# Queues, stores and early order of a DLRM tower kernel: W1, MLP weights and small rows' stores on Scalar's queue, chunk 0 stored in two steps, loads on two semaphores

### Which function is being tuned?

```python
e = jnp.stack([tbl_0[ids[:, 0]], tbl_1[ids[:, 1]], ...], axis=1)       # 1024 x 39 x 16
...
for W in (W0, W1):                                                      # 128 x 39*39, 128 x 128*39
    inter = (x[:, :, None, :] * x_emb[:, None, :, :]).reshape(B, last * F, D)
    x = jnp.einsum('bid,hi->bhd', inter, W)
    outs.append(x.sum(axis=-1))
z = jnp.concatenate(outs, axis=-1)
h = jnp.concatenate([z, dense_ctx], axis=1)
h = jnp.maximum(h @ W_top1 + b_top1, 0.0)
h = jnp.maximum(h @ W_top2 + b_top2, 0.0)
y = h @ W_top3
```

### Which lines change?

Nothing that is computed changes. The loads of a chunk are counted on two semaphores, front (8 transfers) and back (3): VectorE's first product and TensorE's `spread` wait for front alone, the second product for back. Chunk 0's first six gathers have a semaphore of their own and are stored before the other four. Stores run one chunk ahead of loads from chunk 1 on. W1 goes from SyncE (two pieces, ahead of chunk 0) to Scalar's queue (eight pieces, two after each copy of `x1` in chunks 0 to 3); the MLP weights follow after the copy of chunk 4; `store_small` goes to Scalar's queue. The id spreads of the lookups get four more PSUM banks and run ahead of the dense products. One-hot buffers go from 4 to 6; `w0_other` takes the place of one `pairs` buffer.

```diff
-STORES_AHEAD = range(2, 24)
-W1_PIECES = 2
+STORES_AHEAD = range(1, 24)
+W1_PIECES = 8
...
-HOTS = 4
+HOTS = 6
...
-LOADS = (
+FRONT = (
     (0, CIRCLE, 0, 2, CIRCLE_AT + A[0], A[1] - A[0]),
-    (0, CIRCLE, 2, 2, CIRCLE_AT + A[2], A[3] - A[2]),
     REPEATED,
     (CIRCLE, CIRCLE, 1, 2, CIRCLE_AT + C[0], C[1] - C[0]),
-    (CIRCLE, CIRCLE, 3, 1, CIRCLE_AT + C[2], 0),
     (2 * CIRCLE, CIRCLE, 0, 2, CIRCLE_AT + B[0], B[1] - B[0]),
-    (2 * CIRCLE, CIRCLE, 2, 2, CIRCLE_AT + B[2], B[3] - B[2]),
...
-SHARED_LOADS = 6
+BACK = (
+    (0, CIRCLE, 2, 2, CIRCLE_AT + A[2], A[3] - A[2]),
+    (CIRCLE, CIRCLE, 3, 1, CIRCLE_AT + C[2], 0),
+    (2 * CIRCLE, CIRCLE, 2, 2, CIRCLE_AT + B[2], B[3] - B[2]),
+)
...
+        w0_other = pairs[:, 1, 0:2, :].rearrange("p a (b h) -> p (a b) h", h=H)[:, 0:GROUPS, :]
...
-        ids_ps = [x1_ps[:, 0:512], x1_ps[:, 512:1024]]
+        early_ps = [x1_ps[:, 0:512], x1_ps[:, 512:1024]] + [gram_ps[r][:] for r in range(BANKS)]
+        ids_ps = [early_ps[n if n < len(early_ps) else n % 2] for n in range(ALL_GROUPS)]
...
             def store(c):
-                e = c % EMB_SLOTS
-                sp.wait_ge(*gathers_before[c])
-                for lo, hi, row in ((0, gathers[c], 0), (1, 1 + AGAIN, AGAIN_AT)):
...
+                if c == 0:
+                    sp.wait_ge(first_gathered, 16 * FIRST_PART)
+                    store_part(c, 0, FIRST_PART, 0)
+                    store_part(c, 1, 1 + AGAIN, AGAIN_AT)
+                    sp.wait_ge(*gathers_before[c])
+                    store_part(c, FIRST_PART, gathers[c], FIRST_PART * PACK)
+                else:
+                    sp.wait_ge(*gathers_before[c])
+                    store_part(c, 0, gathers[c], 0)
+                    store_part(c, 1, 1 + AGAIN, AGAIN_AT)
...
-                load_parts(sp, c, parts)
...
+                if c == 0:
+                    load_parts(sp, c, FRONT[0:SHARED], front_loaded)
+                    load_parts(sp, c, BACK[0:1], back_loaded)
+                else:
+                    load_parts(sp, c, FRONT, front_loaded)
+                    load_parts(sp, c, BACK, back_loaded)
...
-            for n in range(W1_PIECES):
-                load_w1(n)
...
-                if h is not None and c == FIRST_HOT + h * CHUNKS:
-                    store_small(h)
-                load(c, LOADS[0:SHARED_LOADS] if c == 0 else LOADS)
-                if c == CHUNKS:
-                    for dst, src in ((wt1_sb[:], wt1), (wt2_sb[:], wt2), (b2_sb[:], b2), (wt3_sb[:], wt3)):
-                        sp.dma_start(dst, src).then_inc(mlp_loaded, 16)
+                load(c)
...
-            act.wait_ge(*stored_before[0])
-            load_parts(act, 0, LOADS[SHARED_LOADS:])
-            for n in range(6, ALL_GROUPS):
-                copy_ids(n)
+            share_load()
+            store_small(0)
             for c in range(ALL):
                 k, s = divmod(c, CHUNKS)
+                if c == 3:
+                    store_small(1)
+                if c == 7:
+                    store_small(2)
...
                 copy_x1(c)
+                if c < W1_PIECES // 2:
+                    load_w1(2 * c)
+                    load_w1(2 * c + 1)
+                if c == W1_PIECES // 2:
+                    load_mlp()
...
                 if n == 0:
-                    dve.wait_ge(*loads_before[c])
+                    dve.wait_ge(*front_before[c])
+                    if c == 1:
+                        dve.wait_ge(w0_ready, 1)
                     if c >= 2:
                         dve.wait_ge(x1_done, c - 1)
+                if n == 1:
+                    dve.wait_ge(*back_before[c])
...
-            diagonal(0)
             for n in range(3):
                 multiply(0, n)
+            diagonal(0)
...
             def spread(c):
-                pe.wait_ge(*loads_before[c])
+                pe.wait_ge(*front_before[c])
...
-            for n in range(4):
+            for n in range(8):
                 spread_ids(n)
+            small_group(0)
+            spread_ids(8)
+            spread_ids(9)
+            small_group(1)
             pe.wait_ge(dense_loaded, 16 * 7)
             dense_products(0)
-            small_group(0)
-            spread_ids(4)
-            spread_ids(5)
-            small_group(1)
+            spread_ids(10)
+            spread_ids(11)
+            small_group(2)
             dense_products(1)
-            small_group(2)
-            spread_ids(6)
-            spread_ids(7)
             small_group(3)
-            for n in range(8, ALL_GROUPS):
-                spread_ids(n)
```

More of the change, by code:

```diff
@@ L49 @@
 AGAIN = 5
+FIRST_PART = 1 + AGAIN
 S_ROWS = AGAIN_AT + AGAIN * PACK
@@ L56 @@
 SIXTH = CIRCLE // 6
+SHARED = 4
 REPEATED = (CIRCLE, CIRCLE, 0, 1, 0, 0)
-LOADS = (
+FRONT = (
     (0, CIRCLE, 0, 2, CIRCLE_AT + A[0], A[1] - A[0]),
-    (0, CIRCLE, 2, 2, CIRCLE_AT + A[2], A[3] - A[2]),
     REPEATED,
     (CIRCLE, CIRCLE, 1, 2, CIRCLE_AT + C[0], C[1] - C[0]),
-    (CIRCLE, CIRCLE, 3, 1, CIRCLE_AT + C[2], 0),
     (2 * CIRCLE, CIRCLE, 0, 2, CIRCLE_AT + B[0], B[1] - B[0]),
-    (2 * CIRCLE, CIRCLE, 2, 2, CIRCLE_AT + B[2], B[3] - B[2]),
     (TAIL, SIXTH, 0, 4, CIRCLE_AT, SIXTH),
@@ L137, in build @@
         w0 = sb("w0", [P, GROUPS, H])
-        w0_other = sb("w0_other", [P, GROUPS, H])
         ws = sb("ws", [P, H])
@@ L200, in build @@
         small_loaded = [sem(f"small_loaded{n}") for n in range(EARLY_GROUPS)]
-        small_split = sem("small_split")
-        small_rested = sem("small_rested")
+        small_split = [sem("small_split0"), sem("small_split1")]
+        small_rested = [sem("small_rested0"), sem("small_rested1")]
         hot_done = sem("hot_done")
@@ L207, in build @@
         gathered = [sem(f"gathered{e}") for e in range(EMB_SLOTS)]
+        first_gathered = sem("first_gathered")
         stored = [sem("stored0"), sem("stored1")]
-        loaded = [sem(f"loaded{s}") for s in range(SLOTS)]
+        front_loaded = [sem(f"front_loaded{s}") for s in range(SLOTS)]
+        back_loaded = [sem(f"back_loaded{s}") for s in range(SLOTS)]
         w0_ready = sem("w0_ready")
@@ L232, in build, with load_parts @@
         out_stored = sem("out_stored")
-        loads_before = {c: (loaded[c % SLOTS], 16 * len(LOADS) * (c // SLOTS + 1)) for c in range(ALL)}
+        front_before = {c: (front_loaded[c % SLOTS], 16 * len(FRONT) * (c // SLOTS + 1)) for c in range(ALL)}
+        back_before = {c: (back_loaded[c % SLOTS], 16 * len(BACK) * (c // SLOTS + 1)) for c in range(ALL)}
         gathers = {c: GATHERS if span_of(c) is None else GATHERS - LOOKED_UP[span_of(c)] // PACK for c in range(ALL)}
-        gathers_before = {c: (gathered[c % EMB_SLOTS], 16 * sum(gathers[x] for x in range(c % EMB_SLOTS, c + 1, EMB_SLOTS)))
+        counted = {c: gathers[c] - (FIRST_PART if c == 0 else 0) for c in range(ALL)}
+        gathers_before = {c: (gathered[c % EMB_SLOTS], 16 * sum(counted[x] for x in range(c % EMB_SLOTS, c + 1, EMB_SLOTS)))
                           for c in range(ALL)}
-        stored_before = [(stored[c % 2], 16 * STORES * (c // 2 + 1)) for c in range(ALL)]
+        stored_before = [(stored[c % 2], 16 * (STORES * (c // 2 + 1) + (c % 2 == 0))) for c in range(ALL)]
         block = ctx.enter_context(nc.Block())
-        def load_parts(eng, c, parts):
+        def load_parts(eng, c, parts, done):
             slot, at = c % SLOTS, c * S_ROWS * COLS
@@ L253, in load_parts, with store_part, load @@
                     steps = [[0, CIRCLE // LAST], [COLS, LAST], [1, COLS]]
-                eng.dma_start(dst, bass.AP(scratch.tensor, at + row * COLS, steps)).then_inc(loaded[slot], 16)
+                eng.dma_start(dst, bass.AP(scratch.tensor, at + row * COLS, steps)).then_inc(done[slot], 16)
         @block.sync
         def _(sp):
+            def store_part(c, lo, hi, row):
+                at, count = row * COLS, (hi - lo) * PACK * COLS
+                sp.dma_start(scratch[c, at:at + count].rearrange("(g p d) -> p g d", p=P, d=WIDTH),
+                             emb[:, c % EMB_SLOTS, lo:hi, :]).then_inc(stored[c % 2], 16)
             def store(c):
-                e = c % EMB_SLOTS
-                sp.wait_ge(*gathers_before[c])
-                for lo, hi, row in ((0, gathers[c], 0), (1, 1 + AGAIN, AGAIN_AT)):
[L262 to L275, removed]
+                if c == 0:
[8 more added lines that the diff above has]
+                    store_part(c, 1, 1 + AGAIN, AGAIN_AT)
+            def load(c):
                 h = span_of(c)
@@ L282, in load @@
                     sp.wait_ge(spread_done, c - SLOTS + 1)
-                load_parts(sp, c, parts)
-            def load_w1(n):
-                part = slice(n * FIELDS // W1_PIECES, (n + 1) * FIELDS // W1_PIECES)
-                sp.dma_start(w1_sb[:, part, :], w1[:, part, :]).then_inc(w1_loaded, 16)
+                if c == 0:
[4 more added lines that the diff above has]
+                    load_parts(sp, c, BACK, back_loaded)
```

(95 more changed lines are left out.)

### What did one profiled run look like?

The page is one execution under the profiler, slowest core; times in us unless marked ns, Lnnn a source line. Parts: engine busy times, 40 slices in busy tenths (PEclk is TensorE's granted clock), DMA queues, the critical chain, the costliest instruction groups (busy, mean ns, idle before and its releaser), DMA issues.

```text
span 419.3 us, 10635 instructions
## 1 busy us (share of the span) xinstructions
PE 387.0 (92%) x4494; PEld 367.3 (88%) x4494; DVE 204.9 (49%) x367; ACT 95.6 (23%) x232; POOL 269.3 (64%) x278
## 2 busy tenths in 40 slices
PE   2596869969999999999999999999999999999987
PEld 1366768959999999999999999999999999999986
DVE  3687769937372715471455345543654165604000
ACT  6460001301032202230232113210321033202312
POOL 5777777777777777777777777777777776000000
PEclk9999969989999999999999999999999999999999
DMA  7956567677316766775454454465534545400000
GB/s 253 307 110 126 118 137 144 131 182 183 66 16 139 189 140 149 151 148 114 81 105 90 113 120 105 89 154 110 112 70 94 114 109 113 104 19 2 2 2 0
DMA packets 92847, 47.26 MB, mean 113 GB/s; under 512 B 71520, under 2 KB 76272, under 8 KB 92480
## 3 DMA queue, kind: packets, MB, share of 16 engines
q1 hardware_dynamic: 83918, 44.03, 43.9%
q0 software_dynamic: 8704, 2.25, 5.9%
q10 hardware_dynamic: 178, 0.31, 0.3%
HBM read 42.61 MB, written 3.94 MB: 111 GB/s over the span
## 4 chain that ended last, share of the span: by engine, by line
PE 77%; POOL 10%; SPq 5%; issue 3%; DMA 3%; ACT 0%; DVE 0%; DVEq 0%
PE x_ps L635 38%; PE misc_ps L670 17%; POOL emb L338 10%; PE gram_ps L655 7%; PE x_ps L644 4%; PE misc_ps L686 3%; PE gram_ps L622 3%; SPq L254 2%; PE misc_ps L679 1%; PE misc_ps L678 1%; DMA emb<-table_dram,rows_sb 1%; SPq L272 1%; DMA items<-scratch 1%; SPq L263 1%; PE hot_bank L608 1%
## 5 line engine op out<-in xcount | busy, mean ns | idle before, releaser
L338 POOL DMA_INDIRECT emb<-table_dram,rows_sb x272 | 268.1, 986 | 82.8 <-issue 82.5
L635 PE MATMUL x_ps<-w,pairs 128*128 128x128 f32 x1536 | 197.8, 283 | 2.4 <-DVE pairs L476 1.9
L635 PEld LDWEIGHTS x_ps<-w,pairs 128*128 128x128 f32 x1536 | 181.9, 194 | 6.8 <-issue 2.5
L476 DVE TENSOR_TENSOR pairs<-items 128x512 f32<-128x512 f32 x224 | 140.3, 695 | 48.7 <-PE x_ps L635 29.1
L486 DVE TENSOR_TENSOR spread_e<-gram_ps,consts_sb 128x156 f32<-128x156 f32 x64 | 17.4, 314 | 115.1 <-PE gram_ps L622 108.4
L670 PE MATMUL misc_ps<-gram,w_sb 128*128 128x128 f32 x624 | 71.1, 275 | 1.1 <-DVE gram L534 1.1
L670 PEld LDWEIGHTS misc_ps<-gram,w_sb 128*128 128x128 f32 x624 | 70.3, 192 | 1.2 <-issue 1.2
L380 ACT COPY gram<-gram_ps 128x320 f32<-128x320 f32 x126 | 45.9, 457 | 39.1 <-PE misc_ps L679 24.0
L370 ACT COPY x_sb<-x_ps 128x512 f32<-128x512 f32 x32 | 18.7, 585 | 147.1 <-PE x_ps L635 147.1
L655 PE MATMUL gram_ps<-spread_e,x_sb 32*128 32x80 f32 x1024 | 36.3, 278 | 0.9 <-ACT x_sb L370 0.7
L655 PEld LDWEIGHTS gram_ps<-spread_e,x_sb 32*128 32x128 f32 x1024 | 31.5, 186 | 4.8 <-ACT x_sb L370 0.9
(11 more groups left out here) (43 smaller groups left out, 123.1 us busy)
## 6 DMA issues: line engine op xcount, KB each, us to landing
items<-scratch SPq DMA_DIRECT2D x159, 144.0 KB
items<-scratch SPq DMA_DIRECT2D x64, 72.0 KB
items<-scratch SPq DMA_DIRECT2D x93, 48.0 KB
emb<-table_dram,rows_sb POOLq DMA_INDIRECT x272
scratch<-emb SPq DMA_DIRECT2D x20, 80.0 KB
w_sb<-w_dram SPq DMA_DIRECT2D x1, 1280.0 KB
scratch<-emb SPq DMA_DIRECT2D x32, 40.0 KB
w_sb<-w_dram SPq DMA_DIRECT2D x1, 1216.0 KB
```

What stands on the lines that cost most here:

```text
L338: pool.indirect_dma_start(out=emb[:, e, g, :], out_offset=None, in_=table, in_offset=bass.IndirectOffsetOnAxis(ap=rows_sb[:, c, g:g + 1], ...
L476: last = nc.vector.tensor_tensor(pairs[:, buf, at + x, :], items[:, slot, FACTOR[n], :], items[:, slot, x, :], ALU.mult)
L635: mm = nc.tensor.matmul(x1_block(q), pairs[:, c % 2, 1 + g, q * P:(q + 1) * P], w0[:, g, :], start=(g == 0 and q % 2 == 0), stop=(g == GRO ...
```

### What were the times without the change?

| | before |
|---|---|
| median of 3 runs | 420.84 us |
| profiled execution | 421.1 us, span 419.3 us |
| TensorE matmul busy | 387.0 us (92%) |
| VectorE, ScalarE, GpSimd busy | 204.9, 95.6, 269.3 us |
| DMA moved, first two slices of 10.5 us | 253, 307 GB/s |
| DMA moved over the span | 47.26 MB, mean 113 GB/s |
| share of the chain that ended last | PE 77%, POOL 10%, SyncE's queue 5%, issue 3%, DMA 3% |

### What was expected?

TensorE was taken to bound the kernel, with only idle time and slow clock in the first 110 us to win. Terms -5.6 - 4.0 - 1.5 + 3.0 + 0.5 = -7.6 us gave 413.2 us, range 407.5 to 418.0.

### Faster or slower?

Run time went up by 1.5%.

| | before | after |
|---|---|---|
| median of 10 runs | 420.62 us | 429.64 us |
| ratio after to before | | 1.0152, 95% interval 1.0112 to 1.0193 |
| profiled execution | 421.1 us, span 419.3 us | 425.2 us, span 423.4 us |
| TensorE matmul busy | 387.0 us | 392.0 us |
| VectorE, ScalarE, GpSimd busy | 204.9, 95.6, 269.3 us | 205.3, 95.2, 270.9 us |

What follows compares the result with a forecast made beforehand.

Steps and rivals of the forecast that it cites:

- The bound: Whole kernel: TensorE, busy 387.0 of 419.3 us, bounds it; only its idle time in the first 110 us can be won.
- Gathers some 2.5 us earlier without W1: First 20 us: with W1's 2.5 MB gone from there, gathers were expected some 2.5 us earlier.
- chunk 2's items at 50.5 us: TensorE's first pause: chunk 2's items expected at 50.5 us in place of 56.13, a gain of 5.6 us.
- Chunk 0 starts 7 us sooner: Start of the kernel: chunk 0 starts 7 us sooner, not added because chunk 1 then waits for its own loads.
- The small rows' stores go out a chunk earlier on Scalar's queue: TensorE's second pause, before chunk 5: four small stores no longer hold SyncE for 5.58 us; 4.0 us gained.
- 1.5 us back from the slow clock: After both TensorE pauses: some 1.5 us gained from the slow clock that follows them.
- W1 among the loads: Loads of chunks 1 to 4: W1 moving among them costs about 0.5 us more.
- The new wait for the MLP weights: Second layer, from 100.32 us: MLP weights issued about 96 us need an estimated 7 us, a new wait of 3 us.
- The gains: First 110 us: the three gains of the sum, 5.6 us at chunk 2, 4.0 at chunk 5, 1.5 of clock.
- The way to the slow side: Chunks 1 to 5: Scalar held issuing W1, its copies late, plus late MLP weights: 426 us; slower had chance 0.07.

### Why was the prediction wrong?

The main cause of the slowdown, shown by putting it back and by doing it alone: two loads were issued later. W1 (2.5 MB) moved from the first 20 us to between 41 and 85 us, where every chunk's gathers, stores and loads take turns on the DMA engines. The MLP weights (1.05 MB) moved from 70 us to 93 us, so close to the second layer, which needs them, that it had to wait. With both put back, the changed kernel took 0.9938 of the time before in place of 1.0152; the kernel before with these two moves alone took 1.0295. That the queue is Scalar's isn't the reason: with all weights on it, but W1 issued at 8.4 us and the MLP weights at 58.4 us, the kernel took 0.9887.

It arises before the first second layer (in chunk 5) has ended. From there on the profiles differ by 1.7 us at most; in the three with 311.6 and 311.7 us TensorE had a low clock once more near the end (0.66 from 405 to 410 us with the MLP weights back, 1.00 in the changed kernel):

| kernel | second layer starts, takes | ends | span | span less end |
|---|---|---|---|---|
| before | 100.32, 8.87 | 109.2 | 419.3 | 310.1 |
| changed | 104.39, 8.95 | 113.3 | 423.4 | 310.1 |
| changed, MLP weights back | 104.53, 8.87 | 113.4 | 425.0 | 311.6 |
| changed, W1 back | 99.26, 10.57 | 109.8 | 421.5 | 311.7 |
| changed, both back | 98.26, 8.87 | 107.1 | 417.2 | 310.1 |
| changed, both early on Scalar | 97.31, 8.87 | 106.2 | 417.9 | 311.7 |
| before, late weights alone | 110.63, 11.02 | 121.7 | 431.7 | 310.0 |

Point by point:

- **The bound: right.** TensorE sets the time from about 110 us on, and only what lies ahead of that can be won.
- **"Gathers some 2.5 us earlier without W1", chunk 2's items at 50.5 us, 5.6 us gained: wrong.** GpSimd issued its first 28 gathers at a mean distance of 1.4 us in both kernels: the last gather of chunk 3 was issued at 42.35 us, 41.69 before, although the DMA engines moved 156 in place of 227 GB/s in the first 30 us. It then took 6.50 us to land in place of 3.9, among the loads of chunk 1 and W1's first pieces; with W1 back at the start it took 4.70. The items came at 58.06 us, later than the 56.13 before; with W1 back they came at 56.7 us, again no gain. TensorE's wait at chunk 2 did shrink, from 5.37 to 1.64 us, but it now waited 5.15 us for the items of chunk 1, where it had not waited before.
- **"Chunk 0 starts 7 us sooner", left out of the sum: right to leave out, wrong in size.** It started 3.3 us sooner (29.81 us, 33.10 before), and chunk 1's items, at 45.98 us (45.20 before), took that away.
- **"The small rows' stores go out a chunk earlier on Scalar's queue", 4.0 us gained: wrong as put.** They were issued at 74.62 us, 73.61 before. In Scalar's program they stand behind the copy of chunk 2 and two pieces of W1 (73.76 us), and the sum of the last lookup began only at 73.73 us. The loads of chunk 5 followed at 80.53 us in place of 81.28, and of this 0.75 us nothing reached the second layer. With W1 back at the start the small rows' stores were issued at 72.67 us, the loads of chunk 5 at 77.64, and its `x_ps` began at 91.5 us in place of 96.6; how much of that is the stores' queue isn't shown.
- **1.5 us back from the slow clock: wrong.** The granted clock from 50 to 70 us was 0.76, 0.83 before, and 0.91 from 90 to 110 us in both kernels. Waits moved, and the slow stretches with them: 2.45 us of idling at chunk 5 put one on the matmuls just ahead of the second layer (5.40 us in place of 3.77).
- **W1 among the loads, priced at 0.5 us: wrong, and the cost that was put too low by most.** With the MLP weights back, W1's move is the difference between 1.0086 and 0.9938, 1.5% or 6.2 us. The 0.5 us stood in the sum without a working, although 2.5 MB take about 8 us at the 307 GB/s that the DMA engines moved at the start of the kernel before. Gathers, stores and loads of a chunk form one chain of transfers, each of which waits for the one before to land, and W1 made several of the landings longer: with the MLP weights back, the small rows' stores took 6.91 us with W1 late and 5.61 with W1 early, the item loads of chunk 5 6.22 and 3.78, and TensorE had those items 5.7 us later.
- **The new wait for the MLP weights, 3.0 us: the mechanism was right, the size was not all of it.** The wait was 2.29 us in the changed kernel, 4.03 us with W1 back, 7.76 us in the kernel before with late weights. What the term left out is the clock behind the wait: the second layer took 10.57 and 11.02 us in the latter two, 8.87 us without a wait. With W1 back, the move of the MLP weights is the difference between 1.0048 and 0.9938, 1.1% or 4.6 us.
- **The gains, 11.1 us together (5.6, 4.0 and 1.5): far too large.** With both weights back, all the rest of the change gave 0.6%, 2.6 us; with both early on Scalar's queue 1.1%, 4.8 us.
- **The way to the slow side, 426 us:** the time was near the 427 us that the ratio gives, and late MLP weights were part of it. The other part, Scalar held up by issuing W1, didn't come: two pieces took it 0.8 to 2.1 us to issue, and in the changed kernel TensorE had no wait from 30 to 104 us that Scalar ended. Its waits for items in that time add up to 11.3 us, 11.1 before. I had given a slowdown by over 1% a chance of 0.07.

Two pages of the Trainium skill bear on this. "DMA: Bandwidth & Descriptors", section "Issuing engines are not separate DMA queues", says that transfers started by Scalar, Sync or GpSimd run on the same 16 DMA engines and interleave, so that another issuing engine saves only the time of issuing. The runs agree: W1 on Scalar's queue made the item loads that SyncE had issued for chunk 5 land in 5.59 us in the changed kernel, 3.78 with both weights back, and with all weights early the times of the two queues can't be told apart (0.9887 and 0.9938, with overlapping intervals). "TensorE: Matmul & The Clock Gate", Part 1, says that the array's default state is throttled and that activity releases it. The granted clock of 0.57 behind a wait of 4.03 us, and of 0.50 (1.2 of 2.4 GHz) behind one of 7.76 us, agrees.

What stays open: how much of the gain left comes from the two-step store of chunk 0, the two semaphores, the lookups' order or the small stores' queue. Undoing the stores ahead from chunk 1 changed nothing that could be measured (1.0140 against 1.0152). W1 moved in time and went from two pieces to eight in one step, and eight early pieces weren't tried. With W1 early, the MLP weights were tried at 58 and 70 us only (and late at 90), so where they are best issued isn't known. How long the wait for the late MLP weights is also varied: 2.29 us in the changed kernel's profile, but 7.49 us in a 433 us execution of the same kernel with chunk 1's loads ahead of chunk 2's store.

### What carries over to other kernels?

Before a bulk load is moved, ask what waits for the transfers beside which it will run. At the start of this kernel 2.5 MB made chunk 0 of the changed kernel start later (31.95 to 35.10 us in place of 29.81), and it still ended sooner; among chunks whose gather, store and load wait for each other's landing they cost 6 us. A load needed at a known instant should be issued by its slowest landing ahead (here up to 11 us for 1 MB and a 1 KB piece behind it), and a wait of TensorE is to be priced with the slow matmuls after it.

### What did the runs show of the hardware that was not expected?

- A transfer of 1 KB, issued behind 1 MB on the same queue and beside item loads, took 9.7, 10.9 and 11.1 us to land in three kernels, 7.3 us in a fourth, with W1 back at the start.
- Behind an idle of 4.03 us in the changed kernel with W1 back, the first 4 us of matmuls ran at a granted clock of 0.57, behind one of 7.76 us in the kernel before with the weights late, at 0.50; the 78 matmuls of the second layer took 1.7 and 2.15 us longer than the 8.87 us elsewhere. So a wait of 4.0 us cost 5.7 us, one of 7.8 us 9.9 us.
- Shorter pauses differed: behind 2.45 us of idling the granted clock was 0.64 for 4 us, behind 2.29 us, which began 6.5 us later, it was 1.00, and the second layer took 8.95 us.
- The issue of gathers kept its pace, 1.40 us in the mean at 227 GB/s and 1.43 at 156 GB/s in the first 30 us; only their landing moved (3.9 and 6.50 us for the last one of chunk 3).
